# The next context's transposes: from TensorE to transposing DMAs, in a cross-attention over eight batches

## The chip, the cores and the metric

One core of a Trainium2 chip runs the kernel. The metric is the device time of one execution in microseconds (us); lower is better.

## The reference

Eight batches of 100 query rows `x` (128 wide) attend with 16 heads of 64 to a context of 1444 rows (128 wide):

```python
qh, kh, vh = q @ W_qs, k @ W_ks, v @ W_vs        # split into 16 heads of 64
attn = softmax(einsum("bqhd,bkhd->bhqk", qh, kh) / 8)
out = einsum("bhqk,bkhd->bqhd", attn, vh).reshape(B, Lq, 1024) @ fc_w + fc_b
y = layernorm(out + q) * ln_g + ln_b
```

All inputs and outputs are float32; the context is both keys and values.

## The kernel before

The query and key weights of a head are merged into one matrix A, the value and output weights into M, so that scores are (x A) times the raw context and the output is (weights times the raw context) times M. To keep float32 accuracy at the matmul's faster type, every operand is held as a high and a low half, and a product is three matmuls (high x high, low x high, high x low).

A batch has 16 x 100 = 1600 query rows: 13 tiles of 128, the last one of 64. A tile is a **step**. In step t TensorE (PE) makes the scores of tile t + 1 against three chunks of keys (512, 512, 420; lines 698 to 700), transposes the weights of tile t (lines 828, 830), and does some slots of the product of weights and context (lines 906 to 910). VectorE (DVE) takes maxima of the scores (1077), ScalarE (ACT) makes the exponentials (949) and the high halves of the transposed weights (1044), DVE the low halves (1217). Tiles are in four groups starting at tiles 0, 3, 6 and 9; a group's product runs in the steps of the next group.

The first tile of each group (0, 3, 6, 9) isn't transposed by PE but by DMA, in four parts. GpSimd (POOL) splits the float32 words into 16-bit halves (`halve`, 604), SyncE (SP) issues a transposing DMA (499) into one of three buffers, POOL joins the halves again (`join`, 612), DVE or ACT makes the high half (1229, 1035), POOL the low half (`low_part`, 620). ACT may write the exponentials of tile t + 2 only when tile t is split, since they share a buffer (lines 1056 to 1058).

Each engine's instructions stand in one fixed order, written out by hand; semaphores order the engines among each other. SP's order holds all DMAs: stores of later batches' queries (`store_queries`, 465), their loads, the transposing DMAs, and the next context's load, which is issued in step 3.

Besides, steps have **sides**: work after the product, whose result goes through one of five PSUM banks used in turn (`TURN`). Sides are the output projection, query sets for later batches (`Q`, in batches 0 to 3: batch 0 has one or two in each of the steps 5 to 12, batches 1 to 3 have one in step 5, one in step 7 and some others; batches 1 and 2 also in step 9), and, in steps 6, 8 and 10 of all batches but the last, twelve PE transposes of the next batch's context (`transpose_ctx`, 702), whose halves ACT (978) and DVE (1105) make. DVE makes the low half of a Q of step t in its own step t + 1 (`step_before`, 1169), ahead of which SP can't store it (line 468).

Kinds of batches: 0; 1 to 3, each its own; 4 to 6 (`LOOP`); 7 (`LAST`, without a next context).

## Time and profile before

| what | us |
|---|---|
| three runs, median (lowest to highest) | 608.29 (608.04 to 608.59) |
| the profiled execution: its time | 608.3 |
| its span, first to last instruction | 606.4 |
| DVE busy | 480.4 (79%) |
| ACT busy | 406.4 (67%) |
| POOL busy | 410.1 (68%) |

The span is what the views below divide; the time of an execution holds some 1.9 us around it. Busy shares are averages over the whole span; PE's row stands in the section of rows.

### The profile page before, as it was taken

How to read it: one execution, taken by the hardware profiler on the slowest of the kernel's cores; microseconds unless marked ns; L12 is line 12 of the kernel's file. 1: busy time of each engine (PE TensorE's matmuls, PEld its weight loads, DVE VectorE, ACT ScalarE, POOL GpSimd, SP SyncE). 2: the span in 40 equal slices, each digit the busy share in tenths (PEclk: the TensorE clock that was granted, in tenths of full speed). 3: DMA queues.
4: the chain of work that ended last, by engine and by line, in shares of the span. 5: the costliest groups of instructions: out<-in, count | busy, mean ns of one | idle time of the engine just before them, and what ended most of it. 6: DMA issues, size and time to landing. Idle time of an engine off the chain costs nothing.

```text
span 606.4 us, 10894 instructions
## 1 busy us (share of the span) xinstructions
PE 590.7 (97%) x3498; PEld 521.4 (86%) x3498; DVE 480.4 (79%) x1044; ACT 406.4 (67%) x1082; POOL 410.1 (68%) x468
## 2 busy tenths in 40 slices
PE   8999999999999999999999999999999999999997
PEld 8788878898889898898978988789888988889886
DVE  4768987878878789777897688887887688886884
ACT  3767776667767577666767577665776677666771
POOL 5186546976688665876758777596658866597770
PEclk9999999999999999999999999999999999999999
DMA  6124667756546754477544334435323453221241
GB/s 190 38 54 117 141 147 147 189 159 109 133 96 135 162 130 95 98 138 178 124 64 102 107 91 93 81 84 131 94 67 71 95 142 88 60 70 39 66 67 46
DMA packets 152267, 64.19 MB, mean 106 GB/s; under 512 B 135495, under 2 KB 149523, under 8 KB 152211
## 3 DMA queue, kind: packets, MB, share of 16 engines
q1 hardware_dynamic: 151922, 62.51, 46.0%
q10 hardware_dynamic: 288, 0.98, 0.5%
q8 instruction: 29, 0.48, 0.4%
q14 instruction: 28, 0.22, 0.1%
HBM read 27.15 MB, written 11.93 MB: 64 GB/s over the span
## 4 chain that ended last, share of the span: by engine, by line
PE 73%; DVE 20%; ACT 5%; issue 2%; ACTq 0%; DVEq 0%
PE tbank L828 11%; PE ring L698 8%; PE pv L906 8%; PE pv L908 8%; PE pv L907 8%; PE ring L699 8%; PE ring L700 8%; DVE mx L1077 7%; DVE wt_lo L1217 6%; PE ring L917 5%; ACT wt_hi L1044 2%; ACT weights L949 2%; DVE wt_hi L1229 1%; PE ring L706 1%; DVE ctxT_lo L1105 1%
## 5 line engine op out<-in xcount | busy, mean ns | idle before, releaser
L1077 DVE TENSOR_REDUCE mx<-ring 128x1 f32<-128x512 f32 (+1 forms) x309 | 192.5, 653 | 70.0 <-PE ring L700 69.0
L949 ACT ACTIVATE weights<-ring,neg_max 128x512 f32<-128x512 f32 (+1 forms) x309 | 200.8, 661 | 44.7 <-DVE neg_max L1081 43.9
L1044 ACT ACTIVATE wt_hi<-tbank 128x512 fp32r<-128x512 f32 (+1 forms) x219 | 126.3, 577 | 129.5 <-PE tbank L828 86.4
L612 POOL COPY joined<-turned 128x768 uint16<-128x768 uint16 x124 | 126.8, 1062 | 62.6 <-DMA turned<-joined 62.5
L1217 DVE TENSOR_TENSOR wt_lo<-tbank,wt_hi 128x512 fp32r<-128x512 f32 (+3 forms) x219 | 131.6, 613 | 27.0 <-ACT wt_hi L1044 26.6
L620 POOL TENSOR_TENSOR wt_lo<-joined,wt_hi 128x384 fp32r<-128x384 f32 x124 | 114.4, 944 | 45.6 <-DVE wt_hi L1229 31.7
L698 PE MATMUL ring<-ctxT_hi,q_hi 128*128 128x512 f32 (+1 forms) x309 | 133.4, 432 | 1.9 <-DVE stage L1087 1.5
L604 POOL COPY joined<-weights 128x768 uint16<-128x768 uint16 x124 | 100.3, 836 | 50.4 <-ACT weights L949 45.3
L828 PEld LDWEIGHTS tbank<-ident,weights 128*128 128x128 f32 (+1 forms) x803 | 94.6, 140 | 40.6 <-issue 16.9
L828 PE MATMUL tbank<-ident,weights 128*128 128x128 f32 (+1 forms) x803 | 124.8, 271 | 3.6 <-DVE wt_lo L1217 3.1
L906 PE MATMUL pv<-wt_hi,ctx_hi 128*128 128x384 f32 (+1 forms) x341 | 124.0, 364 | 1.0 <-DVE attended L1117 1.0
L699 PE MATMUL ring<-ctxT_lo,q_hi 128*128 128x512 f32 (+1 forms) x309 | 117.9, 382 | 0.0
L908 PE MATMUL pv<-wt_lo,ctx_hi 128*128 128x384 f32 (+1 forms) x341 | 117.6, 345 | 0.0
L907 PE MATMUL pv<-wt_hi,ctx_lo 128*128 128x384 f32 (+1 forms) x341 | 117.5, 345 | 0.0
L700 PE MATMUL ring<-ctxT_hi,q_lo 128*128 128x512 f32 (+1 forms) x309 | 117.3, 380 | 0.0
L906 PEld LDWEIGHTS pv<-wt_hi,ctx_hi 128*128 128x128 f32 x341 | 64.1, 188 | 4.0 <-issue 2.2
L698 PEld LDWEIGHTS ring<-ctxT_hi,q_hi 128*128 128x128 f32 x309 | 58.3, 189 | 9.5 <-DVE stage L1087 2.3
L700 PEld LDWEIGHTS ring<-ctxT_hi,q_lo 128*128 128x128 f32 x309 | 58.0, 188 | 9.4
L907 PEld LDWEIGHTS pv<-wt_hi,ctx_lo 128*128 128x128 f32 x341 | 64.3, 189 | 1.1
L908 PEld LDWEIGHTS pv<-wt_lo,ctx_hi 128*128 128x128 f32 x341 | 64.0, 188 | 1.3
L949 ACT ACTIVATION_READ_ACCUMULATOR weights<-ring,neg_max 128x1 f32 x309 | 62.6, 203 | 0.0
L699 PEld LDWEIGHTS ring<-ctxT_lo,q_hi 128*128 128x128 f32 x309 | 58.7, 190 | 2.7
(133 smaller groups left out, 610.1 us busy)
## 6 DMA issues: line engine op xcount, KB each, us to landing
q_hi<-q_store_hi SPq DMA_DIRECT2D x28, 200.0 KB, 2.5
q_lo<-q_store_lo SPq DMA_DIRECT2D x28, 200.0 KB, 2.7
ctx_in<-in_ctx_dram SPq DMA_DIRECT2D x7, 704.0 KB
recip_rows<-recip_line SPq DMA_DIRECT2D x24, 192.0 KB, 3.7
q_store_hi<-stage SPq DMA_DIRECT2D x16, 200.0 KB, 2.7
q_store_lo<-stage SPq DMA_DIRECT2D x16, 200.0 KB, 3.7
q_store_hi<-stage SPq DMA_DIRECT2D x16, 150.0 KB, 2.6
q_store_lo<-stage SPq DMA_DIRECT2D x16, 150.0 KB, 3.5
```

The costliest lines, as they stand in the source:

```text
L612: pool.tensor_copy(words.rearrange("p (k h) -> p h k", h=2), source[:, :, :].rearrange("p (h s) r -> p h (s r)", h=2)).then_inc(joined_don ...
L698: pe.matmul(o, q_hi[:, lhs], ctxT_hi[:, parity, keys], start=True, stop=False)
L699: pe.matmul(o, q_hi[:, lhs], ctxT_lo[:, parity, keys], start=False, stop=False)
L700: pe.matmul(o, q_lo[:, lhs], ctxT_hi[:, parity, keys], start=False, stop=True).then_inc(scores_ready, 1)
L828: done = pe.transpose(dst[:, i, 0:r], weights[0:r, t % 2, keys_of(s)], ident[0:r, 0:r])
L906: pe.matmul(pv[:, 0:w], ctx_hi[:, s, :], hi, start=(s == 0), stop=False)
L907: pe.matmul(pv[:, 0:w], ctx_lo[:, s, :], hi, start=False, stop=False)
L908: done = pe.matmul(pv[:, 0:w], ctx_hi[:, s, :], lo, start=False, stop=False)
L949: done = act.activation(weights[:, t % 2, START[c]:START[c] + WIDTH[c]], src[:, 0:WIDTH[c]], ACT.Exp, bias=neg_max[:, t:t + 1], accum_out= ...
L1044: act.activation(wt_hi[g % 2][:, CS * c:CS * c + CS, at:at + r], tbank[k % TBANKS][:, :, 0:r], ACT.Copy).then_inc(wt_hi_done, 1)
L1077: dve.tensor_reduce(mx[:, t, c:c + 1], src[:, 0:WIDTH[c]], AX.X, ALU.max).then_inc(chunk_max, 1)
L1217: done = dve.tensor_tensor(wt_lo[g % 2][:, part, at:at + r], tbank[k % TBANKS][:, 0:n, 0:r], wt_hi[g % 2][:, part, at:at + r].bitcast(F32) ...
```

## The change

The context of batches 1 to 7 is no longer transposed on PE. POOL splits it into 16-bit halves in four parts, SP issues four transposing DMAs a batch, POOL joins the parts, ACT makes the high halves in steps 7, 8, 9 and 10 (one part each), POOL makes the low halves. The joined words, the halves before the transposing and the low halves share the place of `ctxT_lo`. In SP's order parts 0 and 1 stand at step 6 ahead of the weights' parts, parts 2 and 3 at step 8. In POOL's order the splitting of parts 0 and 1 stands at the end of group 1 (step 3's list), and the rest lies in the lists of steps 6 and 9. The weights' and the context's parts are counted together and share the three buffers. The context's three sides no longer take a bank, and the turn of banks runs on from batch to batch. On DVE the piece of the last keys (line 1264 of the kernel before) stands at the end of a step, not in its middle. The rest slot of the context is cleared once at the start, and SP's first load of it waits for that.

```diff
@@ -59,12 +59,13 @@
 
 LOOP, LAST = 4, 5
 BEFORE = {1: [0], 2: [1], 3: [2], LOOP: [3, LOOP], LAST: [LOOP]}
-NEXT_CTX = {6: [("ctxT", 0)], 8: [("ctxT", 1)], 10: [("ctxT", 2)]}
-SIDES = [{t: NEXT_CTX.get(t, []) + ([("proj", 0)] if kind and t == PROJ_STEP else []) for t in range(13)}
+
+CTX_HALVES = {7: [0], 8: [1], 9: [2], 10: [3]}
+SIDES = [{t: [("proj", 0)] if kind and t == PROJ_STEP else [] for t in range(13)}
          for kind in range(LAST)] + [{PROJ_STEP: [("proj", 0)]}]
 for kind, t, e in ((0, 3, ("M", 1)), (0, 3, ("M", 2)), (0, 4, ("M", 3)), (1, 3, ("X", 1))):
     SIDES[kind][t].append(e)
-Q_STEPS = [(0, t) for t in range(5, 13) for _ in range(2 - len(NEXT_CTX.get(t, [])))] + [(1, t) for t in range(3)]
+Q_STEPS = [(0, t) for t in range(5, 13) for _ in range(1 if t in (6, 8, 10) else 2)] + [(1, t) for t in range(3)]
 Q_STEPS += [(1, t) for t in (5, 7, 9)] + [(2, t) for t in (0, 1, 2, 3, 5, 7, 9)] + [(3, t) for t in (0, 1, 2, 3, 5, 7)]
 for n, (kind, t) in enumerate(Q_STEPS):
...
@@ -133,6 +134,19 @@
         before = by_dma(kind).index(t)
         return before if kind == 0 else b * len(by_dma(1)) + (len(by_dma(0)) - len(by_dma(1)) + before)
 
+    def parts(kind):
+
+        made = []
+        for t in by_dma(kind):
+            made += [("w", t, p) for p in range(PARTS)]
+            if kind != LAST:
+                made += {3: [("c", 0), ("c", 1)], 6: [("c", 2), ("c", 3)]}.get(t, [])
+        return made
+
+    def part_no(b, *key):
+        kind = LAST if b == B - 1 else min(b, LOOP)
+        return sum(len(parts(min(n, LOOP))) for n in range(b)) + parts(kind).index(key)
+
     QBLOCKS = HEADS // QG
     QB = QG * Q
...
@@ -198,7 +212,9 @@
         if kind == LAST:
             entries += [("s", TILES, c) for c in range(CHUNKS)]
         for i, e in enumerate(entries):
-            bank_of[kind][e] = TURN[(ends + i - len(entries)) % RING]
+            bank_of[kind][e] = TURN[(ends + i) % RING]
+        ends += len(entries)
+        assert kind != LOOP or len(entries) % RING == 0
     in_order = [list(banks) for banks in bank_of]
...
@@ -229,7 +245,10 @@
         ctx_rest = sb("ctx_rest", [P, P], F32R)
         cut = sb("cut", [P, 1])
         ctxT_hi = sb("ctxT_hi", [P, 2, K], F32R)
-        ctxT_lo = sb("ctxT_lo", [P, 2, K], F32R)
+        next_at = nc.sbuf_base
+        ctxT_lo = sb("ctxT_lo", [P, 2, P * SLOTS], F32R)
+
+        ctxT_whole = nc.alloc_sbuf_tensor_at("ctxT_whole", [P, 2, P * SLOTS], F32, offset=next_at)
         q_hi = sb("q_hi", [P, TILES * P], F32R)
         q_lo = sb("q_lo", [P, TILES * P], F32R)
...
@@ -333,6 +353,14 @@
 
             return (dma_hi_done, n * 2 + p + 1) if p < 2 else (dma_late_hi_done, n * 2 + p - 1)
 
+        def ctx_part(b, p):
+
+
+            return ctxT_whole[:, b % 2, P * PS * p:P * PS * (p + 1)]
+
+        def ctx_columns(p):
+            return slice(P * PS * p, min(P * PS * (p + 1), K))
+
         def batches(body):
...
@@ -490,14 +517,19 @@
             CTX_STEP = 3
             GROUP_STARTS = [group.start for group in GROUPS]
 
-            def turn_part(n, p):
-
-                sp.wait_ge(halved, n * PARTS + (p + 1))
-                if n * PARTS + p >= TURNED_BUFS:
-
-                    sp.wait_ge(joined_done, n * PARTS + p + 1 - TURNED_BUFS)
-                sp.dma_start_transpose(turned_halves[(n * PARTS + p) % TURNED_BUFS][:, :, :], halves[p])\
-                  .then_inc(turned_done[p], 16)
+            def turn_part(m, words):
+
+                sp.wait_ge(halved, m + 1)
+                if m >= TURNED_BUFS:
+
+                    sp.wait_ge(joined_done, m + 1 - TURNED_BUFS)
+                sp.dma_start_transpose(turned_halves[m % TURNED_BUFS][:, :, :], words).then_inc(turned_done[m % PARTS], 16)
+
+            def turn_weights(b, t, p):
+                turn_part(part_no(b, "w", t, p), halves[p])
+
+            def turn_context(b, p):
+                turn_part(part_no(b, "c", p), ctx_part(b + 1, p).bitcast(U16))
 
             def side_stores(kind, t):
...
@@ -510,18 +542,26 @@
                     g = group_of(t)
                     if t in by_dma(kind):
 
-                        n = dma_tile(b, kind, t)
                         bb, gg = (b, g - 1) if g else (b - 1, NG - 1)
-                        turn_part(n, 0)
-                        turn_part(n, 1)
+                        if g == 2 and kind != LAST:
+                            turn_context(b, 0)
+                            turn_context(b, 1)
+                        turn_weights(b, t, 0)
+                        turn_weights(b, t, 1)
                         side_stores(*((kind, t - 1) if t else (min(b - 1, LOOP), TILES - 1)))
                         store_reciprocals(bb, gg)
-                        turn_part(n, 2)
-                        turn_part(n, 3)
+                        turn_weights(b, t, 2)
+                        turn_weights(b, t, 3)
                         spread_reciprocals(bb, gg, bb == 0)
+                    if t == GROUPS[2].stop - 1 and kind != LAST:
+                        turn_context(b, 2)
+                        turn_context(b, 3)
                     if t == CTX_STEP and kind != LAST:
                         sp.wait_ge(ctx_lo_done, b * CHUNKS + CHUNKS)
-                        sp.wait_ge(ctxT_ready, b * CHUNKS + CHUNKS)
+                        if kind:
+                            sp.wait_ge(halved, part_no(b - 1, "c", PARTS - 1) + 1)
+                        else:
+                            sp.wait_ge(ctxT_ready, CHUNKS)
                         load_full(sp, b + 1)
                         load_rest(sp, b + 1)
...
@@ -604,13 +645,35 @@
                 pool.tensor_copy(halves[p].rearrange("p (h k) -> p h k", h=2), words.rearrange("p (k h) -> p h k", h=2))\
                     .then_inc(halved, 1)
 
-            def join(n, p):
-
-                pool.wait_ge(turned_done[p], (n + 1) * 16)
-                words = joined[p][:, :, :].rearrange("p s r -> p (s r)").bitcast(U16)
-                source = turned_halves[(n * PARTS + p) % TURNED_BUFS]
+            def halve_context(b, p):
+
+
+                if p == 0:
+                    pool.wait_ge(ctx_loaded, b * 64 + 128)
+                    pool.wait_ge(scores_ready, b * NC)
+                words = ctx_in[:, PS * p:PS * (p + 1), :].rearrange("p s d -> p (s d)").bitcast(U16)
+                pool.tensor_copy(ctx_part(b + 1, p).bitcast(U16).rearrange("p (h k) -> p h k", h=2),
+                                 words.rearrange("p (k h) -> p h k", h=2)).then_inc(halved, 1)
+
+            def join(m, words):
+
+                pool.wait_ge(turned_done[m % PARTS], (m // PARTS + 1) * 16)
+                source = turned_halves[m % TURNED_BUFS]
                 pool.tensor_copy(words.rearrange("p (k h) -> p h k", h=2),
                                  source[:, :, :].rearrange("p (h s) r -> p h (s r)", h=2)).then_inc(joined_done, 1)
+
+            def join_weights(b, t, p):
+                join(part_no(b, "w", t, p), joined[p][:, :, :].rearrange("p s r -> p (s r)").bitcast(U16))
+
+            def join_context(b, p):
+                join(part_no(b, "c", p), ctx_part(b + 1, p).bitcast(U16))
+
+            def next_ctxT_low(b, p):
+
+                part, parity = ctx_columns(p), (b + 1) % 2
+                pool.wait_ge(ctxT_hi_done, CHUNKS + b * PARTS + p + 1)
+                pool.tensor_tensor(ctxT_lo[:, parity, part], ctxT_whole[:, parity, part],
+                                   ctxT_hi[:, parity, part].bitcast(F32), ALU.subtract).then_inc(ctxT_lo_done, 1)
 
             def low_part(n, g, p):
...
@@ -661,20 +724,38 @@
 
                         low_part(n - 1, g - 1, 2)
                         low_part(n - 1, g - 1, 3)
+                    if g == 2 and kind != LAST:
+                        join_context(b, 0)
+                        join_context(b, 1)
+                    if g == NG - 1 and kind != LAST:
+                        next_ctxT_low(b, 0)
+                        next_ctxT_low(b, 1)
                     halve(b, n, t, 2)
                     halve(b, n, t, 3)
                     if g == 1 and not first:
                         context_halves(b, 2, first)
-                    join(n, 0)
-                    join(n, 1)
+                    join_weights(b, t, 0)
+                    join_weights(b, t, 1)
                     if g == 0:
                         context_halves(b, 0, first)
-                    join(n, 2)
-                    join(n, 3)
+                    if g == 2 and kind != LAST:
+                        halve_context(b, 2)
+                        halve_context(b, 3)
+                    join_weights(b, t, 2)
+                    join_weights(b, t, 3)
                     if g == 0:
                         context_halves(b, 1, first)
+                    if g == NG - 1 and kind != LAST:
+                        next_ctxT_low(b, 2)
+                        next_ctxT_low(b, 3)
                     low_part(n, g, 0)
                     low_part(n, g, 1)
+                    if g == 1 and kind != LAST:
+                        halve_context(b, 0)
+                        halve_context(b, 1)
+                    if g == 2 and kind != LAST:
+                        join_context(b, 2)
+                        join_context(b, 3)
                     if g == NG - 1:
                         low_part(n, g, 2)
...
@@ -807,7 +888,8 @@
                         else:
                             pe.wait_ge(q_loaded[q_block_of(tile)], at * 32)
                     if ahead:
-                        pe.wait_ge(ctxT_lo_done, at * CHUNKS + c + 1)
+                        last_part = min((c + 1) * CS * P - 1, K - 1) // (PS * P)
+                        pe.wait_ge(ctxT_lo_done, CHUNKS + b * PARTS + last_part + 1)
                     wait_for_bank(e, b, kind)
...
@@ -841,9 +923,6 @@
                         project_set(dst, n)
                     elif what == "X":
                         transpose_x(dst, SETS[n]).then_inc(xT_ready, 1)
-                    elif what == "ctxT":
-                        pe.wait_ge(ctx_loaded, b * 64 + 128)
-                        transpose_ctx(dst, n)
                     else:
                         pe.wait_ge(attended_done, b * NG)
...
@@ -973,9 +1052,16 @@
                 act.wait_ge(xT_ready, n + 1)
                 act.activation(xT_hi[:, set_rows(n)], src[:, 0:Q * len(SETS[n])], ACT.Copy).then_inc(xT_hi_done, 1)
 
-            def ctxT_high(src, b, c):
-                act.wait_ge(ctxT_ready, b * CHUNKS + c + 1)
-                act.activation(ctxT_hi[:, b % 2, START[c]:START[c] + WIDTH[c]], src[:, 0:WIDTH[c]], ACT.Copy)\
+            def next_ctxT_high(b, p):
+
+                part = ctx_columns(p)
+                act.wait_ge(joined_done, part_no(b, "c", p) + 1)
+                act.activation(ctxT_hi[:, (b + 1) % 2, part], ctxT_whole[:, (b + 1) % 2, part], ACT.Copy)\
+                   .then_inc(ctxT_hi_done, 1)
+
+            def ctxT_high(src, c):
+                act.wait_ge(ctxT_ready, c + 1)
+                act.activation(ctxT_hi[:, 0, START[c]:START[c] + WIDTH[c]], src[:, 0:WIDTH[c]], ACT.Copy)\
                    .then_inc(ctxT_hi_done, 1)
...
@@ -1055,11 +1138,13 @@
                                 act.wait_ge(wt_ready, turned(bb, 1, c + 1 - CHUNKS))
                             if tile - 2 in by_dma(kind) and c == 0:
 
-                                act.wait_ge(halved, dma_tile(b, kind, tile - 2) * PARTS + PARTS)
+                                act.wait_ge(halved, part_no(b, "w", tile - 2, PARTS - 1) + 1)
                             exp_chunk(src, bb, tile, c)
                     if first and t < LATE_STEPS:
                         start(LATE[t, CHUNKS - 1])
                     side(b, t, kind)
+                    for p in CTX_HALVES.get(t, []) if not last else []:
+                        next_ctxT_high(b, p)
             batches(body)
...
@@ -1256,6 +1339,11 @@
                     next_maximum(2)
                     if t == GROUPS[g].start and (g or not first):
                         reciprocals(*((b, g - 1) if g else (b - 1, NG - 1)))
+                    low_half(1)
+                    if first and t < LATE_STEPS:
+                        start(LATE[t, 1])
+                    step_before(b, t - 1, kind) if t else step_before(b - 1, TILES - 1, kind - 1) if kind == 1 else None
+                    low_half(2)
                     if t - 3 in by_dma(kind):
 
                         n, there = dma_tile(b, kind, t - 3), group_of(t - 3)
@@ -1263,11 +1351,6 @@
                         both = wt_hi[there % 2][LOW, FULL, 0:P]
                         dve.tensor_tensor(both, joined[PARTS - 1][LOW, PS - 1, :], both.bitcast(F32), ALU.subtract)\
                            .then_inc(dma_rest_done, 1)
-                    low_half(1)
-                    if first and t < LATE_STEPS:
-                        start(LATE[t, 1])
-                    step_before(b, t - 1, kind) if t else step_before(b - 1, TILES - 1, kind - 1) if kind == 1 else None
-                    low_half(2)
                     if first and t < LATE_STEPS:
                         start(LATE[t, CHUNKS - 1])
                     if last and t == TILES - 1:
```

Left out are the new semaphore, the wait for the clearing, and places where the counting of parts replaces an index.

## Rows read from the trace of the kernel before

**Rows 1.** The page, part 1: busy us (share of the span) x instructions, by engine
```profile
PE 590.7 (97%) x3498; PEld 521.4 (86%) x3498; DVE 480.4 (79%) x1044; ACT 406.4 (67%) x1082; POOL 410.1 (68%) x468
```

**Rows 2.** Timeline (start us, us, instruction): PE at step starts, batches 4 and 7
```profile
315.07 0.50 PE L698 MATMUL ring<-ctxT_hi,q_hi 128*128 128x512 f32 x1
...
375.06 0.50 PE L698 MATMUL ring<-ctxT_hi,q_hi 128*128 128x512 f32 x1
...
525.50 0.40 PE L698 MATMUL ring<-ctxT_hi,q_hi 128*128 128x512 f32 x1
...
583.53 0.39 PE L698 MATMUL ring<-ctxT_hi,q_hi 128*128 128x512 f32 x1
```

**Rows 3.** Groups by line and form (count, busy us, mean ns, idle): the transposes removed
```profile
L706 PE MATMUL ring<-ident,ctx_in 128*128 128x128 f32 x85 | 13.0, 274 | 0.4 <-DVE stage L1087 0.4
```

**Rows 4.** Groups by line and form: GpSimd's three kinds of piece, ScalarE's copies
```profile
L604 POOL COPY joined<-weights 128x768 uint16<-128x768 uint16 x124 | 100.3, 836 | 50.4 <-ACT weights L949 45.3 <-DVE wt_hi L1264 4.9
...
L612 POOL COPY joined<-turned 128x768 uint16<-128x768 uint16 x124 | 126.8, 1062 | 62.6 <-DMA turned<-joined 62.5
...
L620 POOL TENSOR_TENSOR wt_lo<-joined,wt_hi 128x384 fp32r<-128x384 f32 x93 | 92.9, 1013 | 45.6 <-DVE wt_hi L1229 31.7 <-ACT wt_hi L1035 13.8
...
L1035 ACT ACTIVATE wt_hi<-joined 128x384 fp32r<-128x384 f32 x46 | 21.9, 540 | 0.0
```

**Rows 5.** Timeline: PE around steps 8 to 12 of batches 3, 1 and 0
```profile
289.84 0.40 PE L698 MATMUL ring<-ctxT_hi,q_hi 128*128 128x512 f32 x1
...
305.70 0.38 PE L828 MATMUL tbank<-ident,weights 128*128 128x128 f32 x2
...
309.34 0.39 PE L698 MATMUL ring<-ctxT_hi,q_hi 128*128 128x512 f32 x1
...
143.16 0.40 PE L698 MATMUL ring<-ctxT_hi,q_hi 128*128 128x512 f32 x1
...
163.24 0.39 PE L698 MATMUL ring<-ctxT_hi,q_hi 128*128 128x512 f32 x1
...
65.49 0.40 PE L698 MATMUL ring<-ctxT_hi,q_hi 128*128 128x512 f32 x1
...
89.61 0.40 PE L698 MATMUL ring<-ctxT_hi,q_hi 128*128 128x512 f32 x1
```

**Rows 6.** Timeline: SyncE's queue and VectorE, batch 3; SyncE's queue, batch 0
```profile
294.31 0.56 DVE L1087 TENSOR_TENSOR stage<-ring,stage 128x400 fp32r<-128x400 f32 x1
...
295.32 0.50 SPq L470 DMA_DIRECT2D q_store_lo<-stage  x1
...
296.99 2.56 SPq L499 DMA_TRANSPOSE turned<-joined  x2
...
304.80 1.01 DVE L1229 TENSOR_SCALAR wt_hi<-joined 128x384 fp32r<-128x384 f32 x2
...
72.55 2.57 SPq L499 DMA_TRANSPOSE turned<-joined  x2
```

**Rows 7.** Timeline: GpSimd in step 9 of batch 3
```profile
297.06 1.71 POOL L620 TENSOR_TENSOR wt_lo<-joined,wt_hi 128x384 fp32r<-128x384 f32 x2 [0.80 <-ACT wt_hi L1035]
...
300.93 2.03 POOL L612 COPY joined<-turned 128x768 uint16<-128x768 uint16 x2 [0.56 <-DMA turned<-joined]
```

**Rows 8.** One line's instructions: the transposing DMAs, all 124
```profile
DMA to landing us min/median/max: 2.5/2.6/6.3
```

**Rows 9.** Timeline: ScalarE in steps 10 and 11 of batch 3
```profile
303.48 0.69 ACT L949 ACTIVATE weights<-ring,neg_max 128x512 f32<-128x512 f32 x1
...
306.33 0.60 ACT L1044 ACTIVATE wt_hi<-tbank 128x512 fp32r<-128x512 f32 x1 [0.20 <-PE tbank L828]
```

**Rows 10.** Timeline and windows (engines' busy us, PEclk, DMA share, GB/s): context load, batch 4
```profile
342.35 1.20 SPq L430 DMA_DIRECT2D ctx_in<-in_ctx_dram  x3
...
347.00:348.00 1.00, 1.00 (x9) 1.00 (x8) 0.97 (x4) 0.71 (x2) 0.00 (x0) 1.00 0.03 9
```

**Rows 11.** Timeline: PE's first transposes
```profile
4.70 1.09 PE L732 MATMUL tbank<-ident,w_in 128*128 128x128 f32 x4
```

More of the change, by code:

```diff
@@ L352, in read_out @@
                 return copied(("M", n))
-            if what == "ctxT":
-                return ctxT_lo_done, b * CHUNKS + (CHUNKS + n + 1)
             return y_ready, b
@@ L1019, in side @@
                         xT_high(src, n)
-                    elif what == "ctxT":
-                        ctxT_high(src, b + 1, n)
             def body(b, kind):
@@ L1100, in q_low, with ctxT_low @@
                    .then_inc(q_lo_done, 1)
[L1102 removed]
+            def ctxT_low(src, c):
                 part = slice(START[c], START[c] + WIDTH[c])
[L1104 to L1106 removed]
+                dve.wait_ge(ctxT_hi_done, c + 1)
+                dve.tensor_tensor(ctxT_lo[:, 0, part], src[:, 0:WIDTH[c]],
+                                  ctxT_hi[:, 0, part].bitcast(F32), ALU.subtract).then_inc(ctxT_lo_done, 1)
             def attend(b, g, pv=pv):
@@ L1179, in step_before @@
                         xT_low(src, n)
-                    elif what == "ctxT":
-                        ctxT_low(src, b + 1, n)
                     else:
@@ L1225, in high_part @@
                     def high_part(tile, p):
-                        n, of = dma_tile(b, kind, tile), group_of(tile)
-                        dve.wait_ge(joined_done, n * PARTS + (p + 1))
+                        of = group_of(tile)
+                        dve.wait_ge(joined_done, part_no(b, "w", tile, p) + 1)
                         dve.tensor_scalar(wt_hi[of % 2][:, PS * p:PS * p + PS, 0:P], joined[p][:, :, :], 1.0, None,
```

16 lines of the change are left out of this document (7 added, 9 removed).

## The prediction

> **What bounds the kernel now.** I read the busy shares first. TensorE (PE) is busy 97% of the span and no other engine over 80% [rows 1], so time goes only where PE's instruction stream gets shorter or is kept waiting. Next the step starts on PE: a step is one query tile, thirteen make a batch, and the first matmul of line 698 in a step marks its start. In batch 4, which still prepares the next context, steps 0 to 10 take 375.06 - 315.07 = 59.99 us; in batch 7, which has no next context, 583.53 - 525.50 = 58.03 us [rows 2]. The difference of 1.96 us is what preparing the next context costs a batch in its present form, bank turns included. PE hardly ever waits; but the orders of the other engines leave little slack in steps 8 to 12, and the change puts its new work there.
>
> **What is removed.** 77 full transposes and seven narrow ones go from PE (seven batches of eleven and one). Their mean is 274 ns, but that is how long one is in the pipeline; the 85 on these banks occupy 13.0 us, 153 ns each [rows 3]. So 77 x 0.153 = 11.8 us leave PE, 1.7 a batch, and the narrow ones beside; the 1.96 above agrees. (The Trainium skill, "TensorE: Matmul & The Clock Gate", Part 4, gives about 275 ns for a transpose inside a kernel; charged in full to the 84 that would be some 23 us. The row has the same length for one and yet a smaller price, since neighbours overlap.)
>
> **What is added, by price.** GpSimd (POOL) gets 4 splittings, 4 joinings and 4 subtractions a batch; the nearest rows are 0.84, 1.06 and 1.01 us [rows 4], in sequence about 0.8, 1.0 and 0.97. That is some 11 us a batch on an engine now busy 68%. ScalarE (ACT) makes four copies of 0.54 us [rows 4] in place of three. VectorE (DVE) loses three subtractions. The DMA queue of SyncE (SP) gets 28 transposing DMAs. Their sums fit; the orders decide.
>
> **Batches 1 to 3: a new wait, and what it costs.** These batches, and batch 0, make queries for later batches, and step 7 holds one such set ("Q"). SP stores a set when DVE has made its low half, in its own step 8. SP works strictly in program order: it stores Q of step 7 and only then, at its step 8, turns context parts 2 and 3. POOL in turn joins parts 2 and 3 before it splits the weights of tile 9. I time batch 3 from z, PE's start of step 8 (289.84 [rows 5]), step by step:
> - DVE's low half ends at 294.87; the second store is issued at 295.32 for 0.50 [rows 6]. SP's next transfer can go at 295.9, z + 6.1: this is context part 2. A transposing DMA takes SP 1.28 (2.56 for two [rows 6]), so part 3 goes at z + 7.35.
> - Landing: the transfer issued at 296.99 in just this place behind the stores was waited for by POOL until 300.93 [rows 6, 7], 3.9 later; over all 124 it is 2.5 to 6.3, median 2.6 [rows 8]. I take 3.8 and 3.4, near the row of this place. Part 2 lands at z + 9.9, part 3 at 10.75; the joins end at 10.95 and 11.95.
> - POOL then has, in order: two splittings of tile 9 (1.6), two subtractions of tile 6 (1.7 [rows 7]), two of context (1.95), two splittings of tile 9 (1.6). The last ends at z + 18.75.
> - ACT may not overwrite these weights before: its exponentials of tile 11 wait. They started at 303.48 = z + 13.64 [rows 9]; now at 18.75, 0.69 for the first third, and PE transposes from z + 19.55. Queued behind on ACT: the copy of context part 3, the copies for step 11.
> - POOL joins two parts of tile 9 (2.0): z + 20.75. DVE begins its step 11 (before at 304.80 [rows 6]) with copies of them, so it ends these at 21.3, then a maximum (to 21.95) and the first low half of step 11 (to 22.65). PE's third set of transposes needs that bank: 22.65, 0.5, then two product slots of three matmuls (1.07). Step 12 starts at z + 24.25.
> - Before, it started at 309.34, z + 19.50 [rows 5]: 4.75 later. z itself comes about 0.65 earlier (four transposes, some bank wait). Batch 3 gets 4.1 longer.
>
> In batches 1 and 2 step 9 has a Q too, so step 12 began 20.08 after z (163.24 - 143.16 [rows 5], batch 2 the same): 4.17 - 0.65 = 3.5 each. With landings of 2.5 a batch gains back 1.05; with 6.3 it loses 2.4 more.
>
> **Batch 0.** Two Qs in step 7, four stores: the first transfer behind them went at 72.55, 7.06 after z = 65.49 [rows 5, 6]. At the shortest landing (2.5) part 3 is there at 10.9 and joined at 11.95, as above; with its two Qs (0.95) step 12 starts at z + 25.15, against 89.61 - 65.49 = 24.12. Less 0.65: +0.4, between -1 and +2.
>
> **Batches 4 to 6.** No Q: SP is free in step 8. The context load was issued by 343.55 and moved almost nothing after 347 [rows 10], so POOL begins at about 347.6. To the last splitting of tile 9 it has 12 splittings, 8 joinings and 9 other pieces, 9.6 + 8.0 + 7.3 = 24.9 us without a gap: 372.5. PE would want the first exponential of tile 11 after the first three matmuls of step 11, some 375.06 - 1.96 + 0.7 = 373.8; it is there at 373.3. The joins end at 374.5; DVE comes to the second part near 374.3 (PE's step 11, less the 1.2 that steps 6 to 9 save, and half a copy of 1.01 [rows 6]), so 0.25 is lost. ACT had only 0.20 idle ahead of its step-11 copies [rows 9], PE comes 0.6 earlier there, and the copy of the last context part still lies ahead: 0.2. So 1.96 - 0.45 = 1.5 is gained a batch; between 2.0 and nothing, since POOL has no slack left.
>
> **Costed at nothing.** The bank turns now run on from batch to batch; batch 7's did so before, so the 1.96 holds this. The last keys' piece moves behind DVE's side work of the step: POOL's fourth splitting waits for it, and comes later than before in the groups concerned; uncovered it would be one low half, 0.6 a group, and the wait that it no longer causes on DVE is worth at most as much. The clearing of the rest slot, and SP's wait for it, lie under the first loads.
>
> **Sum.** 0.4 + 3.5 + 3.5 + 4.1 - 3 x 1.5 = +7.0 us on the profiled execution, 608.3 us (span 606.4 and 1.9 around it); the median of the runs is the same 608.3. Forecast: 615.3 us.
>
> **Rivals.**
> - *All hidden* (the other side): every transfer and POOL piece lies beside PE's work, and seven batches give 1.96 less 0.2 on ACT, 12.3, and the bank waits for Q in batches 1 to 3 go: 595 us. For it: the shares, and batches 4 to 6. Against: it decides at POOL's joins; the first exponential of tile 11 is wanted near z + 14.6 (305.70 [rows 5], two sets of transposes earlier) and the chain from the joins is 7.6, so part 2 must have landed by z + 5 or so, and the row has the store ahead of it issued at just that time. It needs an order in SP other than the code's.
> - *The wait is shorter*: landings near 2.5 and the splittings of tile 9 covered better, one to two microseconds a batch less, 609 us. For it: the median landing.
> - *POOL falls behind in batches 4 to 6 as well*: with 1.5 us more in landings or in its 29 pieces their gain is gone: 619.8 us. For it: no slack. Against: POOL's durations hardly vary.
> - *The clock falls in the new gaps*: PE would stand some 4 us in step 11 of batches 1 to 3. Now it works in every slice and the granted clock is 1.00, the 2.4 GHz level, also in the window of [rows 10]. In its first microseconds after standing still four transposes took 1.09 us, 272 ns each, against 153 [rows 3, 11]; that this was the 1.2 GHz level is my reading. At most it worked so up to 5.8 us of the span; 5.8 x (1 - 153/272) = 2.5 us a gap, 622.8 us. (The Trainium skill, "TensorE: Matmul & The Clock Gate", Part 1, puts an idle array at 1.2 GHz; no stretch of this trace has such a gap.)
>
> **How the numbers follow.** Chances: forecast 0.55 (its own range 610 to 621), all hidden 0.13, shorter wait 0.09, POOL behind everywhere 0.11, clock 0.12. The range 606 to 625 leaves out the hidden case and the far end of the clock's. A difference within 0.2% (1.2 us) can't be told from none. Faster: 0.15 (hidden, and a little of the shorter wait); same 0.05; slower 0.80.
>
> **What would show it.** Right: in batches 1 to 3 step 11 of PE stands some 4 us before its transposes, ACT's exponentials wait for POOL's splitting, POOL's joining waits for a transfer that SP issued behind the stores, and these batches take 76 to 77 us (now 73), while batches 4 to 6 take 68.5 to 69 (now 70). Wrong: batch 3 shorter than before, or the context's part 2 issued before Q's stores; or batches 4 to 6 no shorter.

## The result: slower by 1.7%, and where the time went

The changed kernel takes 619.25 us (median of four runs: 617.17, 618.76, 619.73 and 629.28), the kernel before 608.16 in runs beside it: ratio 1.017, 95% interval 1.015 to 1.018. A run over 1.5% above the fastest of its kernel (here the last) counts as slow: it is in the median, but in no ratio, here and below. The profiled execution took 618.76 us, with a span of 616.9 against 606.4.

The page of the changed kernel: busy us by engine, then PE's busy tenths and the granted clock over the span, then the chain.

```profile
PE 584.9 (95%) x3414; PEld 517.3 (84%) x3414; DVE 464.9 (75%) x1023; ACT 406.2 (66%) x1089; POOL 484.1 (78%) x553
...
PE   8999979999799996999979999899999999899997
...
PEclk9999987999999999999989999999999999999999
...
PE 52%; POOL 19%; DVE 10%; DMA 7%; ACT 5%; issue 4%; SPq 2%; POOLq 0%; ACTq 0%; DVEq 0%
```

Against [rows 1], PE has 84 instructions fewer, but its busy time fell by only 5.8 us, and its idle time grew from 15.7 to 32.0 us: PE now waits. POOL has 74 us more and takes 19% of the chain. The clock line is below 9 in three slices. The same by batch, from step 0 to the next batch's step 0 (window, length, busy us with counts, then the granted clock, DMA share, GB/s); first after, batches 0 to 7:

```profile
14.62:102.20 87.58, 80.20 (x464) 68.66 (x463) 63.26 (x135) 58.14 (x156) 56.61 (x62) 0.94 0.45 102
102.20:176.91 74.71, 71.45 (x418) 63.80 (x416) 57.51 (x128) 49.74 (x135) 60.06 (x67) 0.98 0.70 153
176.91:254.45 77.54, 72.45 (x416) 64.33 (x415) 58.72 (x129) 51.12 (x138) 61.75 (x70) 0.98 0.61 131
254.45:330.10 75.65, 71.64 (x413) 63.76 (x413) 57.45 (x127) 50.63 (x137) 61.66 (x69) 0.98 0.61 129
330.10:399.52 69.42, 66.98 (x394) 59.17 (x394) 54.05 (x120) 47.86 (x131) 61.53 (x69) 1.00 0.52 105
399.52:467.52 68.00, 66.86 (x394) 59.17 (x394) 54.35 (x122) 48.02 (x132) 61.09 (x69) 1.00 0.55 107
467.52:536.47 68.95, 67.09 (x395) 59.15 (x394) 54.97 (x121) 48.00 (x132) 61.80 (x70) 1.00 0.51 106
536.47:616.90 80.43, 75.40 (x451) 67.54 (x450) 58.43 (x138) 48.07 (x130) 51.01 (x57) 1.00 0.32 59
```

and the kernel before, batches 0 to 3 (4 to 6 took 70.18, 70.19 and 70.06; 7 with the end 80.90):

```profile
14.60:96.03 81.43, 77.58 (x477) 66.53 (x476) 65.53 (x138) 57.88 (x154) 44.97 (x48) 1.00 0.41 94
96.03:168.85 72.82, 71.98 (x430) 64.21 (x428) 60.37 (x131) 50.09 (x135) 50.79 (x57) 1.00 0.69 153
168.85:242.18 73.33, 72.48 (x427) 64.72 (x427) 60.23 (x132) 51.08 (x138) 51.23 (x57) 1.00 0.57 128
242.18:315.07 72.89, 72.07 (x425) 64.11 (x424) 59.87 (x131) 50.83 (x137) 51.07 (x57) 1.00 0.61 123
```

Batch 0 is 6.15 us longer, batches 1 to 3 are 1.89, 4.21 and 2.76 longer, batches 4 to 6 are 0.76, 2.19 and 1.11 shorter. With 0.47 less in batch 7 that is the 10.5 between the spans. What PE waited for (us in total, times, longest):

```profile
PE tbank L910 <- ACT weights L1028: 14.8, 8, 3.5
PE tbank L910 <- DVE wt_lo L1300: 6.2, 11, 1.3
PE ring L779 <- DMA q_lo<-q_store_lo: 2.3, 1, 2.3
```

The first line is the new one. Batch 3 shows where it comes from, queue by queue (start us, us, instruction, idle before it):

```profile
306.08 0.51 SPq L497 DMA_DIRECT2D q_store_lo<-stage  x1
306.69 2.66 SPq L526 DMA_TRANSPOSE turned<-ctxT_whole  x2
...
310.08 2.09 POOL L662 COPY ctxT_whole<-turned 128x768 uint16<-128x768 uint16 x2 [1.34 <-DMA turned<-ctxT_whole]
312.08 1.60 POOL L645 COPY joined<-weights 128x768 uint16<-128x768 uint16 x2
313.64 1.70 POOL L683 TENSOR_TENSOR wt_lo<-joined,wt_hi 128x384 fp32r<-128x384 f32 x2
315.30 1.99 POOL L675 TENSOR_TENSOR ctxT_lo<-ctxT_whole,ctxT_hi 128x384 fp32r<-128x384 f32 x2
317.23 1.59 POOL L645 COPY joined<-weights 128x768 uint16<-128x768 uint16 x2
...
318.92 0.69 ACT L1028 ACTIVATE weights<-ring,neg_max 128x512 f32<-128x512 f32 x1 [3.55 <-POOL joined L645]
...
319.75 0.66 PE L910 MATMUL tbank<-ident,weights 128*128 128x128 f32 x4 [2.83 <-ACT weights L1028]
...
325.03 0.39 PE L779 MATMUL ring<-ctxT_hi,q_hi 128*128 128x512 f32 x1
```

Read it downwards: SP issues the turns of context parts 2 and 3 behind the stores of Q; POOL, with nothing else allowed by its order, waits 1.34 us for part 2 and joins both; only then come its pieces for tile 9, the last of which ends at 318.82; ACT had stood 3.55 us for it and PE stands 2.83.

Batch 0 has a second stall, ahead of step 12:

```profile
88.80 0.40 SPq L510 DMA_DIRECT2D q_hi<-q_store_hi  x1
...
93.23 0.50 PE L779 MATMUL ring<-ctxT_hi,q_hi 128*128 128x512 f32 x1 [2.30 <-DMA q_lo<-q_store_lo]
```

SP issued the load of batch 1's first queries at 88.80; in the kernel before at 85.19. And behind the stalls stand stretches at the lower clock (same columns as the batch windows: the stretch after step 11's stall in batch 0, the one after the second stall, the one in batch 3):

```profile
84.82:88.23 3.41, 3.41 (x13) 2.86 (x12) 2.71 (x5) 2.78 (x9) 2.31 (x3) 0.50 0.54 122
95.06:101.89 6.83, 6.83 (x25) 5.43 (x24) 4.51 (x11) 2.91 (x9) 2.18 (x4) 0.50 0.23 60
320.34:323.75 3.41, 3.41 (x13) 2.84 (x12) 2.69 (x6) 2.25 (x7) 2.56 (x4) 0.50 0.53 109
```

PE is busy all through them and the granted clock is 0.50, the 1.2 GHz level. Batches 1 and 2 have one of 3.41 us each; the kernel before has none in its batches.

### The profile page after: what moved, and what is told of

Read it like the earlier page. It is cut to its first block, busy times and chain, and to the rows that moved or that the text cites. A ratio compares the mean times of both kernels' runs of the same rounds, so it can differ in the third digit from the quotient of the medians.

```text
span 616.9 us, 10839 instructions
## 1 busy us (share of the span) xinstructions
PE 584.9 (95%) x3414; PEld 517.3 (84%) x3414; DVE 464.9 (75%) x1023; ACT 406.2 (66%) x1089; POOL 484.1 (78%) x553
## 4 chain that ended last, share of the span: by engine, by line
PE 52%; POOL 19%; DVE 10%; DMA 7%; ACT 5%; issue 4%; SPq 2%; POOLq 0%; ACTq 0%; DVEq 0%
PE tbank L910 9%; PE ring L779 6%; PE pv L985 6%; PE ring L780 6%; PE ring L781 6%; PE pv L986 5%; PE pv L987 5%; POOL joined L645 5%; POOL wt_lo L683 4%; POOL joined L662 4%; DVE mx L1162 4%; PE ring L996 3%; DMA turned<-ctxT_whole 3%; DVE wt_lo L1300 3%; ACT weights L1028 3%
## 5 line engine op out<-in xcount | busy, mean ns | idle before, releaser
L910 PE MATMUL tbank<-ident,weights 128*128 128x128 f32 (+1 forms) x803 | 128.6, 277 | 21.1 <-ACT weights L1028 14.8
L910 PEld LDWEIGHTS tbank<-ident,weights 128*128 128x128 f32 (+1 forms) x803 | 96.3, 143 | 61.9 <-issue 22.8
L781 PE MATMUL ring<-ctxT_hi,q_lo 128*128 128x512 f32 (+1 forms) x309 | 118.8, 385 | 0.0
```

What stands on the lines that cost most here:

```text
L781: pe.matmul(o, q_lo[:, lhs], ctxT_hi[:, parity, keys], start=False, stop=True).then_inc(scores_ready, 1)
L910: done = pe.transpose(dst[:, i, 0:r], weights[0:r, t % 2, keys_of(s)], ident[0:r, 0:r])
```

## Experiments

Every ratio is to the kernel before, run on the same chip beside it.

**SP's order alone.** The turns of parts 2 and 3 go ahead of the stores.

```diff
-                    if t == GROUPS[2].stop - 1 and kind != LAST:
-                        turn_context(b, 2)
-                        turn_context(b, 3)
...
                         load_rest(sp, b + 1)
+                    if t == GROUPS[2].stop - 2 and kind != LAST:
+                        turn_context(b, 2)
+                        turn_context(b, 3)
                     if t + 1 < TILES and t + 1 not in GROUP_STARTS:
                         side_stores(kind, t)
```

> Only SP's order differs from the changed kernel (618.8 us): in batches 0 to 6 the turns of context parts 2 and 3 are issued ahead of the stores of step 7's queries. Theory A (the order on SP makes the stall of step 11): part 2 is on its way about 4 us earlier, so POOL no longer waits the 1.3 us for it in batches 1 to 3 and joins both parts 1.3 to 1.4 us earlier; step 11's stall (2.8 to 3.5 us) shrinks by that, 614 to 615 us in all. More than that is not to be had from this alone, since POOL reaches the joins only then. Theory B (POOL's own added 11 us a batch make it late, whatever the order on SP): the stall keeps its length within 0.4 us, 618 to 619 us. The stores that come later may cost something elsewhere.

Measured: 610.57 us, ratio 1.001 (0.998 to 1.003); span 608.3. The loss is gone, which is theory A, but its size was missed: I had taken the 1.34 us of batch 3 for every batch. POOL's joins of context parts, by count, busy us, mean ns and idle time before them, first in the changed kernel,

```profile
L662 POOL COPY ctxT_whole<-turned 128x768 uint16<-128x768 uint16 x28 | 28.9, 1074 | 13.8 <-DMA turned<-ctxT_whole 13.8
```

then here:

```profile
L662 POOL COPY ctxT_whole<-turned 128x768 uint16<-128x768 uint16 x28 | 28.8, 1076 | 1.4 <-DMA turned<-ctxT_whole 1.3
```

In the changed kernel POOL waited 3.70, 2.19, 4.84 and 1.34 us in batches 0 to 3. What remained was mostly in batch 0 (84.67 us, with a wait of 3.8 ahead of step 12 and one stretch of 3.41 at the lower clock), waits of 1.2 and 1.5 in steps 8 and 9 of batch 1 (74.96), and a stall of 2.4 in step 11 of batch 3 (74.30), with another such stretch behind it. So this order alone shortens the stalls of step 11, but doesn't remove the one of batch 3.

**POOL's order alone.**

```diff
-CTX_HALVES = {7: [0], 8: [1], 9: [2], 10: [3]}
+CTX_HALVES = {7: [0], 8: [1], 10: [2, 3]}
...
                     if g == NG - 1 and kind != LAST:
-                        next_ctxT_low(b, 0)
-                        next_ctxT_low(b, 1)
+                        join_context(b, 2)
                     halve(b, n, t, 2)
                     halve(b, n, t, 3)
+                    if g == NG - 1 and kind != LAST:
+                        join_context(b, 3)
...
                     join_weights(b, t, 0)
                     join_weights(b, t, 1)
+                    if g == NG - 1 and kind != LAST:
+                        next_ctxT_low(b, 0)
+                        next_ctxT_low(b, 1)
...
-                    if g == 2 and kind != LAST:
-                        join_context(b, 2)
-                        join_context(b, 3)
```

Here `g == NG - 1` is POOL's pass of tile 9, `g == 2` that of tile 6; CTX_HALVES is the order of ScalarE's copies.

> Only the order on POOL differs (with ScalarE's copy of context part 2 one step later): in the pass of tile 9 POOL first splits parts 0 and 1 of the weights and makes the two late low halves, then joins context part 2, splits weights parts 2 and 3, and then joins context part 3; the low halves of context parts 0 and 1 come behind the joining of the weights. Theory A (what stands ahead of the last splitting of tile 9 in POOL's order makes the stall): in batch 3 the last splitting comes some 3 us earlier (3.1 us of joins with the wait, 1.9 of low halves taken away, one join of 1.0 back), the stall of 2.8 to 3.5 us in step 11 of batches 0 to 3 is nearly gone, and with it the stretches of lower clock behind it: batches 1 to 3 about 71.5 each, 605 to 610 us in all. Theory B (too much work on POOL for any order): the stall turns up in step 11's second wait or in step 12, and the time stays at 616 or above.

Measured: 609.33 us, ratio 0.999 (0.996 to 1.002); the profiled execution, with a span of 603.3, was the fastest of ten. Theory A: batches 1 to 3 take 72.8, 71.4 and 73.0, the stalls in step 11 are 0.5 to 1.1 us, and the clock falls only once, at batch 0's wait for the query load (4.3 us here). What I had not expected are two waits of 1.6 us in step 0 of batches 3 and 4. VectorE around the first of them, with POOL beside it:

```profile
243.59 2.93 DVE L1353 TENSOR_TENSOR wt_hi<-joined,wt_hi 36x128 fp32r<-36x128 f32 x1
...
244.00 2.38 POOL L645 COPY joined<-weights 128x768 uint16<-128x768 uint16 x3
246.67 0.83 POOL L645 COPY joined<-weights 128x768 uint16<-128x768 uint16 x1 [0.30 <-DVE wt_hi L1353]
```

The last keys' piece, otherwise 0.3 to 1.1 us, stands until POOL's run of copies ends, and the fourth of these waits for it.

**The first query load alone.** `FIRST_LOADS = {9: ...}` becomes `{8: ...}`.

> Only the first load of batch 1's queries differs: SP issues it at its step 8 in batch 0, ahead of the turns of tile 9, instead of at its step 9 behind them. Theory A (the second stall of batch 0 comes from this load being pushed back in SP's queue by the late turns): the 2.3 us ahead of step 12's scores and the lower clock behind it (6.8 us long) go; batch 0 takes 82 to 85 us in place of 87.5, 614 to 616 us in all. Theory B (step 12 waits for something else as well, the turned context for example): batch 0 stays at 86.5 or more, 618 us or more.

Measured: 619.83 us, ratio 1.018 (1.012 to 1.023). The second stall of batch 0 is gone and the batch takes 83.42, as theory A says; but batches 2 and 3 took 80.42 and 78.25 in this execution. POOL waited 5.2 and 4.4 us for context part 2 there, the clock fell for 6.83 us in each, and batch 2 began with a wait of 2.0 us behind a piece of 3.2 us on VectorE. So the worth of the load alone doesn't show in the total, which misses the 614 to 616 of theory A: the lengths of batches 2 and 3 vary between executions by as much, and the interval of the ratio is wide.

**Work in the stalls.**

```diff
+                    if first and ahead and c == 0:
+                        wait_for_bank(e, b, kind)
+                        for _ in range(14):
+                            pe.matmul(dst[:, 0:P], ident[:, :], ident[:, :], start=True, stop=True)
...
+                    if t == FILL_STEP and c == 0 and b < 4:
+                        for _ in range(18):
+                            pe.matmul(dst[:, 0, :], ident[:, :], ident[:, :], start=True, stop=True)
+                        pe.wait_ge(exp_done, b * NC + (CHUNKS * t + c + 1))
```

`FILL_STEP` is 11; the first piece stands ahead of step 12's scores in batch 0.

> Work is added: 18 matmuls of a constant into the bank of step 11's first transposes, while PE waits there for the exponentials in batches 0 to 3, and 14 ahead of step 12's scores in batch 0. Nothing that PE waits for comes earlier. Theory C (a good part of the loss is the lower clock after these stalls): the granted clock stays at 1.0 through batches 0 to 3, the stalls keep their length, and the steps behind them shorten by up to half of the 3.4 us stretches (1.5 us in each of batches 1 to 3, 3 to 4.5 us in batch 0): 610 to 614 us. Theory D (the lower clock lies where PE would have waited anyway): the clock stays at 1.0 and the time is within 1.5 us of 618.8.

Measured: 620.33 us, ratio 1.018 (1.014 to 1.022). As a total it decides nothing, since the 18 matmuls took longer than the stall (batch 3, x36 by the profile's count):

```profile
319.64 4.18 PE L914 MATMUL tbank<-ident 128*128 128x128 f32 x36
...
327.27 0.39 PE L780 MATMUL ring<-ctxT_hi,q_hi 128*128 128x512 f32 x1
```

and two hold-ups of the last keys' piece (3.2 and 4.9 us) fell into batches 2 and 5. Step by step it says more: the clock stayed at 1.00 but for one stretch of 3.41 us, after the hold-up in batch 2, and step 12 of batch 0 took 6.02 us in place of 8.97. In step 11 the price of the clock is read from the changed kernel itself: from POOL's last splitting to step 12 it is 325.03 - 318.82 = 6.21 us in batch 3, with the lower clock, and 462.37 - 456.82 = 5.55 in batch 5, without: 0.66. Batch 5 has no Q, but batches 1 and 2 of the run with SP's order alone had no fall either and took 5.55 as well, while batch 3 of that run, with a stretch of 3.41, took 6.21; with the stretches of 6.83 in batches 2 and 3 of the run with the first load alone it was 7.03 and 7.26. At the full clock PE waits 0.76 us for VectorE's low half in that stretch, so part of the slower work costs nothing. So theory D fits batches 1 to 3, and theory C step 12 of batch 0. An estimate from these rows, 3 x 0.66 and 2.95, puts the lower clock at some 5 us of the 10.5, without batch 0's first stretch.

**POOL's order and the load together.**

> The order on POOL of the second experiment and the earlier load of the third together, in the changed kernel. The trace of the second experiment (span 603.3 us) still has one wait of 4.3 us in batch 0, ahead of step 12's scores, with a stretch of lower clock of 6.8 us behind it. Theory A (that wait is for the query load, pushed back in SP's queue by the turns of tile 9): it goes, batch 0 comes from 85.7 to 79 to 81 us, the time to 598 to 602 us. Theory B (another late piece takes its place in batch 0): 604 us or more.

Measured: 596.96 us, ratio 0.979 (0.976 to 0.982); the clock is 1.00 in every batch. Batch 0 takes 79.48. Theory A, and 1 us below its range. None of the long hold-ups occurred in the profiled execution, the fastest of the four (593.14).

**The last keys' piece on POOL** (a tensor_tensor of 36x128 behind its fourth late low half, with a wait on either side), and the low halves of context parts 2 and 3 ahead of two joins.

> As the run before, with two more changes on POOL: the last keys' piece (36x128, both inputs in SBUF) is made by POOL behind its fourth late low half, no longer by VectorE; and the low halves of context parts 2 and 3 come ahead of the joining of weights' parts 2 and 3. Theory A (VectorE's piece stands still while POOL has its instructions running, 2.9 to 4.9 us long in the traces of three of the runs so far, and PE then waits 1.6 to 2.8 us in step 0 or 10; and a late transfer of tile 9's part 2 holds up the low half that step 12 waits for): none of these waits is left, 1 to 4 us less than the run before, 594 to 600 us, with less spread between runs. Theory B (the small piece and its two waits cost POOL more than the rare holdup costs VectorE): the same as the run before or up to 2 us more.

Measured: 599.44 us, ratio 0.986 (0.984 to 0.987). The direction is theory B's, and more than its 2 us: 2.5 us slower by the medians, some 4 by the ratios, with POOL 1.5 to 2.3 us busier in each of batches 1 to 7 (batch 4: 63.04 against 61.52), and PE waiting 0.9 to 1.7 us for VectorE's low half in step 11 of batches 0 to 3 (0.55 to 0.85 in the run before); in batch 3 VectorE had stood 1.40 us for POOL's joining ahead of that. The runs lie closer together, as theory A says: 598.9 to 600.3, against 593.1 to 597.0 for three of the four of the run before and 603.5 for the fourth; with so few it is weak evidence. The two changes weren't tried apart.

**The last keys' piece alone, on the kernel before.** The block moves behind `low_half(2)`.

> The kernel before with the last keys' piece alone moved behind VectorE's third low half and side work of the step, as the change does. Theory A (as costed in the forecast: nothing, POOL's fourth splitting waits for it a little longer beside other work): within 1.2 us of the kernel before. Theory B (at its new place it meets POOL's instructions more often and holds up VectorE and POOL): 1 to 3 us more.

Measured: 604.78 us, ratio 0.994 (0.993 to 0.995). Both theories fall: it is 3.7 us faster. Batch 3 in the kernel before, VectorE, POOL and PE:

```profile
282.50 0.58 DVE L1264 TENSOR_TENSOR wt_hi<-joined,wt_hi 36x128 fp32r<-36x128 f32 x1
283.11 0.57 DVE L1087 TENSOR_TENSOR stage<-ring,stage 128x400 fp32r<-128x400 f32 x1
...
282.12 0.82 POOL L604 COPY joined<-weights 128x768 uint16<-128x768 uint16 x1
...
283.74 0.50 PE L698 MATMUL ring<-ctxT_hi,q_hi 128*128 128x512 f32 x1 [0.50 <-DVE stage L1087]
```

and with the piece moved:

```profile
278.36 0.55 DVE L1087 TENSOR_TENSOR stage<-ring,stage 128x400 fp32r<-128x400 f32 x1
278.93 0.29 DVE L1269 TENSOR_TENSOR wt_hi<-joined,wt_hi 36x128 fp32r<-36x128 f32 x1
...
278.96 0.50 PE L698 MATMUL ring<-ctxT_hi,q_hi 128*128 128x512 f32 x1
```

The rows are from the end of step 6, and PE's from the start of step 7. The piece stood behind POOL's copy with a set of queries queued behind it on VectorE, and PE waited for the bank of those queries. Batch 0, which has most such sets, gained 2.2 us (79.27), batches 1 to 3 0.3 to 0.4 each, batches 4 to 6 nothing. That is 3.3 us; another 1.1 between the two traces lies ahead of batch 0's first step (13.49 against 14.60), a start that varies from 13.7 to 14.9 in the other runs. So the piece is worth between 3.3 us, by the batches, and 3.7, by the medians.

**SP's order on top of the piece on POOL.**

> As the second run of this set, with SP's order of the first experiment as well (context parts 2 and 3 turned ahead of the stores of step 7's queries). Theory A (with POOL joining these parts in the pass of tile 9, they are there in time in either order): within 1.5 us of that run. Theory B (the landing of part 2 still sets when POOL comes to the last splitting of tile 9 in batches 1 to 3): 1.5 to 4 us less, from batches 0 to 3.

Measured: 597.81 us, ratio 0.982 (0.981 to 0.984): 1.6 less than without SP's order, clear of the noise but on the border of the two theories. Not decided by this run; the next one puts the question again.

**All three orders.** POOL's, SP's and the load, with the piece on VectorE.

> POOL's order and the early query load (the run with 597.0 us, ratio 0.979 to the kernel before), and SP's order with them. Theory A (POOL's order has taken the landing of context part 2 off the path): the same within 1.5 us. Theory B (some wait for part 2 is left in batches 0 to 3): 1.5 to 4 us less, ratio 0.973 to 0.977.

Measured: 594.46 us, ratio 0.980 (0.976 to 0.983), the same as the 0.979 without SP's order: theory A. POOL's joins of context parts have no idle time at all in front of them here. Batch 4 begins with a hold-up of the last keys' piece (2.75 us) and takes 69.82. Batches 0, 1, 3 and 5:

```profile
14.92:93.07 78.15, 75.23 (x464) 65.10 (x463) 62.92 (x134) 57.24 (x153) 54.74 (x60) 1.00 0.48 107
93.07:163.75 70.68, 69.61 (x418) 62.51 (x416) 58.34 (x130) 50.51 (x138) 60.05 (x68) 1.00 0.78 168
...
235.01:306.27 71.26, 69.96 (x412) 62.49 (x412) 57.45 (x127) 50.55 (x138) 61.04 (x69) 1.00 0.64 137
...
376.09:443.59 67.50, 66.56 (x395) 59.26 (x395) 54.41 (x122) 48.11 (x132) 60.95 (x69) 1.00 0.54 108
```

**The piece at its old place again, with POOL's order and the load.**

> POOL's order and the early query load, but the last keys' piece at its old place on VectorE, ahead of the second low half. On the kernel before, the move of this piece alone gave 3.7 us (ratio 0.994). Theory A (the gain is the piece's own: it no longer holds up the low halves behind it when POOL's instructions keep it waiting): 2 to 5 us more than with the piece at the end, ratio 0.983 to 0.988. Theory B (the gain came from waits that the changed kernel no longer has, those of PE on a bank in step 6): within 1.2 us.

Measured: 600.10 us, ratio 0.987 (0.984 to 0.990): theory A. The move of the piece keeps its worth in the changed kernel.

**SP's order and the load, POOL's as in the change.**

> SP's order and the early query load, with POOL's order as the change has it. With SP's order alone the traces of batches 0 to 3 had 1.3 us of POOL's waiting for context part 2 left, of 12.1, and the stall of 3.8 us ahead of step 12 in batch 0. Theory A (the order on SP and the early load undo the loss, without POOL's): batch 0 at 80 to 81 us, ratio 0.987 to 0.995 (600 to 605 us). What is left against the run with POOL's order is then the price of the joins of parts 2 and 3 standing ahead of tile 9 on POOL. Theory B (POOL's order is what counts): 0.998 or above.

Measured: 597.85 us, ratio 0.983 (0.981 to 0.984): theory A, and lower than its range. Batch 0 is at 78.17. With parts 2 and 3 turned early, POOL's joins ahead of tile 9 leave a wait of 1.5 us in step 11 of batch 3 and less in the batches before it.

So the change with its instructions in another order is worth some 2%: SP's two moves (-9.9 us), POOL's order and the load (-11.5) or all three (-13.3) turn the +11 us round. Not all of it is the new path: with the piece at its old place 1.3% is left (0.987). The version with all three orders beats both kernels.

## Why the prediction was right, and where it was wrong

The forecast of 615.3, slower, was borne out in direction and in its range; the time was 619.25. By its steps:

**The chain of batches 1 to 3: right.** In batch 3 (z = 300.50) part 2 was issued at z + 6.19 (forecast 6.1), POOL's last splitting ended at 18.32 (18.75), PE's transposes began at 19.25 (19.55), step 12 at 24.53 (24.25; 24.14 and 25.82 in batches 1 and 2). The last stretch took 0.6 longer than forecast, about the price of the lower clock there. SP's order alone takes POOL's wait for part 2 from 12.1 us in batches 0 to 3 to 1.4, and leaves 1.1 to 2.4 us of waits in step 11 of these batches (2.8 to 3.5 in the changed kernel); POOL's order alone leaves 0.6 to 1.1. So both halves of the cause are shown.

**The sum of these batches: 8.9 us measured, 11.1 forecast.** Two terms were mis-sized. z came 1.6 us earlier in the batch and not 0.65: in batch 3, steps 6 and 7 took 9.98 us in place of 11.28, of which the piece's move alone gives 0.40 (10.88). And step 12 became 0.5 to 0.7 shorter, for which the forecast has no term. The landings also differ more between batches than one figure holds: POOL's wait was 1.3 to 4.8 us.

**Batch 0: the step that failed.** +0.4 was forecast, between -1 and +2; it was +6.15. The landing came about as worked out (part 2 issued 7.35 after z, 7.06 forecast, and joined 2.8 later, 2.5 forecast); step 12 began 28.96 after z, not 25.15. Left out was what SP has queued behind the late turns of tile 9: the load of batch 1's queries, 3.6 us later, which PE awaited for 2.3; the rest of the 3.8 us is POOL's last splitting, 0.5 later than forecast, and a longer stretch from there to step 12. The forecast asked what POOL's lateness does to PE, and not what it does to SP's own later transfers. The second stall brought the second fall of the clock, which costs some 2.9 us (step 12, 8.97 against 6.02 with work in the stall).

**Batches 4 to 6: 4.1 gained, 4.5 forecast.** The mechanism was right (POOL without slack: 0.8 to 2.2 us of waits in step 11 are left). With POOL's order and the load, or with all three, the best of these batches take 67.4 to 67.6, so taking the context off PE is worth up to 2.8 a batch and not 1.96: batch 7, from which that was read, still had 4.56 us in step 6, where the changed kernel's take 4.1.

**The edits costed at nothing: wrong for one.** The last keys' piece was put down as worth nothing. The trace of before had the answer, in PE's wait of 0.50 for the queries' low half and in the piece's place in front of that; I looked at who waits for the piece, and not at who waits for what stands behind it. It is worth 3.3 to 3.7 us, so the rest of the change is that much dearer than the total shows. Batch 0 came out 5.75 us above its term, batches 1 to 3 2.2 below theirs, where the piece has its part: that the total is nearer than the terms are is luck. The bank turns and the clearing of the rest slot were not tried alone.

**The rivals.** The clock did fall, behind every step-11 stall of batches 0 to 3; PE did work at the 1.2 GHz level there: four transposes took 1.05 us (86.33 in batch 0), about the 1.09 that I read so in [rows 11]. For those rows themselves the view gives 1.00, so that reading isn't shown. But a gap's price was put at up to 2.5 us from PE alone, and it is 0.66 where PE waits for other engines anyway; in batch 0's step 12, where it doesn't, 2.9. (The Trainium skill, "TensorE: Matmul & The Clock Gate", Part 1, puts an idle array at 1.2 GHz; the trace agrees as to the level, 0.50 behind the stalls.) The stalls themselves were 2.75, 3.54 and 2.83 us in batches 1 to 3, and not some 4. *All hidden* was put at 595 us and said to need another order on SP than the code's: with SP's order alone it is 610.57, with the early load as well 597.85, with all three orders 594.46. That this last is near the 595 is in part luck, since the sum held 1.76 a batch and nothing for the piece. *The wait is shorter* did not come either: part 2 took 2.7 to 4.8 us from issue to landing in batches 0 to 3. *POOL behind everywhere* did not come. The batch lengths named as signs (76 to 77 for batches 1 to 3, 68.5 to 69 for 4 to 6) were met on average in the second case (68.8), and were 74.7 to 77.5 in the first.

## To carry to other kernels

When work moves to a queue that runs in program order, list everything behind the new instruction in that queue, transfers for the next stage included, and ask of each who waits for it; batch 0 was lost on the one entry that was left out. A path that makes a kernel slower may be right and only stand at the wrong place: here moving SP's turns and one load by one step turned a loss of 1.7% into a gain of as much, the piece's move included. A small instruction's price is the delay of what is queued behind it, and not its own duration.

## What was not expected of the hardware

A 36x128 subtraction on VectorE with both inputs in SBUF takes 0.28 us at least, and up to 0.94 in the kernel before and 1.13 in the changed one; in executions of other orders it took 2.7 to 4.9 in single cases, mostly until a run of POOL's instructions ended (243.59 in POOL's order alone); in the run with SP's order and the load it got in between two of them after 2.99. VectorE's copies of 128x384 from SBUF kept to 0.54 to 0.56 us beside the same work. (The Trainium skill, "SBUF — State Buffer", section "SBUF: two separate sides", says that VectorE and GpSimd share a port pair, and that an operation of VectorE with two SBUF inputs and one of GpSimd that reads SBUF exclude each other: the first to start has the pair for its whole instruction, and the other blocks. The trace fits this, the piece being the long one beside POOL's work, and shows VectorE left out over three GpSimd copies in a row.) Why it happens in one execution and not in the next of the same kernel stays open.

The stretches at 1.2 GHz were 3.41 or 6.83 us long and began during stalls of 2.0 to 4.3 us of PE or up to 1.9 us behind them; in the changed kernel PE was busy throughout each of them. Not every stall brings one: in the run with the first load alone, 2.73 us in step 11 of batch 1 were followed by none.
